# VectorE's edge step in two parts tied to the gathers, with fp32 Q rows, array halves and packed bases

## The diff under test

The Q table holds fp32 rows (64 values) in place of three bf16 parts, and two fp32 products with the identity (128 columns each) turn the four gathered tiles, two tiles at a time. H1 then holds the first two tiles' 256 edges in partitions 0 to 63 and the last two tiles' in 64 to 127, and the P products and the second layer run once per half, on half of the rows or columns of the array. Only P is split into three parts, so seven rounds of splitting remain of fourteen, and the Q table is stored from ScalarE's evictions. Each gather raises a semaphore (`gather_issued`) when GpSimd is through with it. VectorE waits for the first gather of the next batch, runs two compares, the other one-hots and adds; then waits for the third gather and runs the other two compares. The three bases that VectorE reads per batch are packed into one word and unpacked in registers. All four index buffers are loaded ahead of the loop.

```diff
-        q_tab = dram("q_tab", (SCOLS, PARTS * HID), BF16)
+        q_tab = dram("q_tab", (SCOLS, HID), F32)
...
-        w2s = sb("w2s", [HID, HID2], F32)
+        w2s = sb("w2s", [2 * HID, HID2], F32)
...
+        ident = work[:, 7600 - P:7600]
-        r = Region(work[:, :])
-        gat = r.take(SLOTS * TILES * PARTS * HID // 2).bitcast(BF16).rearrange("p (s j k n) -> p s j k n", s=SLOTS, j=TILES, k=PARTS)
+        r = Region(work[:, 0:7600 - P])
+        gat = r.take(SLOTS * TILES * HID).rearrange("p (s c u n) -> p s c u n", s=SLOTS, c=2, u=2)
...
+        H1, H2, H3, CP = banks[0:2], psum[:, 2:4, 0:BATCH // 2], psum[:, 2, BATCH // 2:], banks[6:8]
...
+            def store_table(table, rows, lo, hi, landed_at):
+                sp.dma_start(table[lo * P:hi * P, :].rearrange("(b p) c -> p b c", p=P), rows[:, lo:hi, :]).then_inc(landed_at, 16)
+            sp.wait_ge(s_evac, PQ_AT + 4)
+            store_table(q_tab, qf, 0, 16, s_qtab)
             sp.wait_ge(s_idxd, 16)
-            load_indices(0, 0)
-            load_indices(1, 1)
-            sp.wait_ge(s_pq2, 4)
-            store_table(q_tab, 0, 0, 16, s_qtab)
+            for q in range(SLOTS):
+                load_indices(q, q)
+            sp.wait_ge(s_evac, PQ_AT + 7)
+            store_table(q_tab, qf, 16, BLOCKS, s_qtab)
             sp.wait_ge(s_pq2, 7)
-            store_table(q_tab, 0, 16, BLOCKS, s_qtab)
+            prows = pp[:, :, :, :].rearrange("p b k f -> p b (k f)")
+            store_table(p_tab, prows, 0, 16, s_ptab)
+            store_table(p_tab, prows, 16, BLOCKS, s_ptab)
             sp.wait_ge(s_clear0, 1)
             sp.dma_start(sT[0:80, :], C[0:80, 0:2 * SCOLS].bitcast(F32)).then_inc(s_clears, 16)
             sp.dma_start(C[0:64, T0:TA].bitcast(F32), C[0:64, 0:2 * SCOLS].bitcast(F32)).then_inc(s_clears, 16)
-            sp.wait_ge(s_pq2, 11)
-            store_table(p_tab, 1, 0, 16, s_ptab)
-            sp.wait_ge(s_pq2, 14)
-            store_table(p_tab, 1, 16, BLOCKS, s_ptab)
             sp.wait_ge(s_tab, 16)
             sp.wait_ge(s_rel, 32)
...
-                    load(i, i % 2, (i + 2) % SLOTS)
+                    load(i, i % 2, (i + 2) % SLOTS if i >= 2 else None)
...
-                    G.indirect_dma_start(out=gat[:, q, j, :, :].rearrange("p k f -> p (k f)"), out_offset=None, in_=q_tab,
-                                         in_offset=bass.IndirectOffsetOnAxis(ap=idx[:, q, j:j + 1], axis=0)).then_inc(landed[q], 16)
+                    G.indirect_dma_start(out=gat[:, q, j % 2, j // 2, :], out_offset=None, in_=q_tab,
+                                         in_offset=bass.IndirectOffsetOnAxis(ap=idx[:, q, j:j + 1], axis=0),
+                                         engine_sem=gather_issued).then_inc(landed[q], 16)
...
-                    first_part(0, n)
+                    k = len(groups(n))
+                    A.activation(qf[:, 4 * n:4 * n + k, :], half_of(bank, 0, k), ACT.Copy)
+                    A.activation(part(n, 0), half_of(bank, 1, k), ACT.Copy).then_inc(s_evac, 1)
-                        for i in range(7, 14):
-                            first_part(*HALVES[i])
-                            second_part(i - 1)
-                        second_part(13)
+                        second_part(n)
...
-                A.activation(h1s, H1[s][0:HID, :], ACT.Relu).then_inc(h1_out, 1)
+                A.activation(h1s, H1[s][:, 0:BATCH // 2], ACT.Relu).then_inc(h1_out, 1)
...
-            V.tensor_scalar(tabN[:, :, 0:2], pn, float(HI), None, ALU.mult).then_inc(s_keyN, 1)
+            link(V.scalar_tensor_tensor(out=bmx[:, :], in0=pn[:, :, 0], scalar=float(NEAR - 1), in1=pn[:, :, 1], op0=ALU.mult, op1=ALU.add))
+            V.tensor_scalar(tabN[:, :, 0], bmx[:, :], float(NEAR // 2), None, ALU.add).then_inc(s_keyN, 1)
...
+            third_part(6)
+            dve.wait_ge(s_tab, 16)
+            V.tensor_reduce(flags[:, 0:1], tab[:, :].rearrange("o (g c) -> o g c", c=TABC)[:, :, 3], AX.X, ALU.max).then_inc(flag_set, 1)
+            rows = tab[:, :].rearrange("o (g c) -> o g c", c=TABC)
+            link(V.tensor_scalar(rows[:, 1:, 2], rows[:, 0:BATCHES - 1, 7], 7 + NODE_BITS, None, ALU.logical_shift_left))
+            link(V.tensor_tensor(rows[:, 1:, 2], rows[:, 1:, 2], rows[:, 1:, 0], ALU.bitwise_or))
...
-                                ALU.is_equal)
+                                ALU.is_equal).then_inc(ohC_made[0], 1)
+                if later(i, 2) and j == 0:
+                    dve.wait_ge(cp_done[1], i - 1)
-                if j % 2:
-                    made.then_inc(ohC_made[j // 2], 1)
+                if j == 3:
+                    made.then_inc(ohC_made[1], 1)
-            def load_bases(at, n):
+            def load_word(at):
-                    tab[0:1, bass.ds(at, n)], (mybir.EngineType.DVE,), min_val=0, max_val=(NODES - 1) * HI,
-                    skip_runtime_bounds_check_because=CLAMPED)[1]
+                    tab[0:1, bass.ds(at, 1)], (mybir.EngineType.DVE,), min_val=0, max_val=2 ** 31 - 1,
+                    skip_runtime_bounds_check_because=CLAMPED)[1][0]
-                if later(i, 2):
-                    sums, *counts = load_bases(TABC * (i - 1) - 1, 3)
-                    return (node(sums), *counts)
-                return (None, *load_bases(TABC * (i - 1), 2))
+                word = load_word(TABC * (i - 1) + (2 if later(i, 2) else 0))
+                first = node((word >> 7) & ((1 << NODE_BITS) - 1))
+                second = node(first + (word & (NEAR - 1)) - NEAR // 2)
+                return (node(word >> (7 + NODE_BITS)) if later(i, 2) else None, first * HI, second * HI)
...
                 dve.wait_ge(s_clears, 32)
                 dve.wait_ge(s_clear2, 1)
-            def step(i, s, loads):
+            def beside_gather(count):
+                if count is not None:
+                    dve.wait_ge(gather_issued, count)
+            def step(i, s, loads, first):
                 ahead = loads is not None
-                onehots_s(i, s)
                 if ahead:
+                    beside_gather(first)
+                    onehots_c(i + 1, 1 - s, 0)
+                    onehots_c(i + 1, 1 - s, 1)
+                    onehots_lo(i + 1, 1 - s)
+                    onehots_hi(i + 1, 1 - s)
                     onehots_p(i + 1, 1 - s, loads)
                 if later(i, 1):
                     base = bases_for(i)
+                onehots_s(i, s)
                 if later(i, 2):
                     add_sums(i - 2, base[0])
-                if ahead:
-                    onehots_lo(i + 1, 1 - s)
-                    onehots_c(i + 1, 1 - s, 0)
-                    onehots_hi(i + 1, 1 - s)
-                    onehots_c(i + 1, 1 - s, 1)
                 if later(i, 1):
                     add_count(i - 1, 0, base[1])
                 if ahead:
+                    beside_gather(None if first is None else first + 2)
                     onehots_c(i + 1, 1 - s, 2)
+                    onehots_c(i + 1, 1 - s, 3)
                 if later(i, 1):
                     add_count(i - 1, 1, base[2])
-                if ahead:
-                    onehots_c(i + 1, 1 - s, 3)
             def edges():
                 onehots_p(0, 0, 16)
+                for j in range(TILES):
+                    onehots_c(0, 0, j)
                 onehots_lo(0, 0)
                 onehots_hi(0, 0)
-                for j in range(TILES):
-                    onehots_c(0, 0, j)
...
-                    step(i, i % 2, 16 * ((i + 1) // 2 + 1))
+                    step(i, i % 2, 16 * ((i + 1) // 2 + 1), None)
-                    step(2 * m + 1, 1, 16 * m + 32)
-                    step(2 * m + 2, 0, 16 * m + 32)
-                step(BATCHES - 1, 1, None)
+                    step(2 * m + 1, 1, 16 * m + 32, 8 * m + 9)
+                    step(2 * m + 2, 0, 16 * m + 32, 8 * m + 13)
+                step(BATCHES - 1, 1, None, None)
-                add_sums(BATCHES - 1, node(load_bases(TABC * BATCHES - 1, 1)[0]))
+                add_sums(BATCHES - 1, node(load_word(TABC * BATCHES - 1)))
...
-            pe.wait_ge(s_evac, PRE + 7)
+            pe.wait_ge(s_evac, PRE)
-                for j in range(TILES):
-                    for k in range(PARTS):
-                        last = T.matmul(bank[0:HID, j * P:(j + 1) * P], gat[:, q, j, k, :], identb[:, :],
-                                        start=start and j == 0 and k == 0, stop=not start, skip_group_check=True)
+                for c in range(2):
+                    last = T.matmul(bank[:, c * P:(c + 1) * P], gat[:, q, c, :, :].rearrange("p u f -> p (u f)"), ident,
+                                    start=start and c == 0, stop=not start, skip_group_check=True)
+                return last
+            def rows_p(bank, s, u, windows, start):
+                return T.matmul(bank[u * HID:(u + 1) * HID, 0:BATCH // 2], windows, ohT[:, s, u * 256:(u + 1) * 256],
+                                start=start, stop=False, skip_group_check=True)
```

(110 more changed lines are left out.)

## The computation

```python
h = relu(layernorm(x))
msg = concat([h[dst], h[src] - h[dst]], -1)         # edge_index = (src, dst)
m = relu(relu(relu(msg @ W1 + b1) @ W2 + b2) @ W3 + b3) @ W4 + b4
x = x + segment_sum(m, dst) / max(count(dst), 1)
h = relu(layernorm(x))
# ten rounds: out = 0.9 * segment_sum(w * out[dst], src) + 0.1 * h
```

## Where the time went without the edit

| what | us |
|---|---|
| median of three runs (range) | 1406.99 (1405.17 to 1410.09) |
| the profiled execution: time, span | 1404.02, 1402.2 |
| PE, PEld busy | 1310.0, 946.6 |
| DVE, ACT, POOL busy | 953.4, 630.6, 807.3 |
| gathers of line 479 (POOL): 784, mean 976 ns | 765.5 busy, 250.9 idle before them |
| Q rows turned, line 1205 (PE): 2352, mean 222 ns | 169.6 |
| second layer, line 1232 (PE): 392, mean 646 ns | 221.9 |
| compares of line 833 (DVE): 784, mean 348 ns | 272.8 |
| chain of waits by engine | POOL 36%, PE 25%, issue 18%, DMA 11%, SPq 5% |

### Its profile

The page is one execution under the profiler, slowest core; times in us unless marked ns, Lnnn a source line. Parts: engine busy times, 40 slices in busy tenths (PEclk is TensorE's granted clock), DMA queues, the critical chain, the costliest instruction groups (busy, mean ns, idle before and its releaser), DMA issues.

```text
span 1402.2 us, 45136 instructions
## 1 busy us (share of the span) xinstructions
PE 1310.0 (93%) x15116; PEld 946.6 (68%) x15116; DVE 953.4 (68%) x2694; ACT 630.6 (45%) x1084; POOL 807.3 (58%) x819
## 2 busy tenths in 40 slices
PE   5799999999999999999999999999998899999997
PEld 3466565665556656665555565556557889999997
DVE  8677666666666666666666666666666846667674
ACT  5565555555555555555555555555554810000000
POOL 7577777777777777777777777777760400000000
PEclk8699999999999999999999999999997999999999
DMA  5533333332333333233333333333320000000000
GB/s 123 124 63 62 64 64 62 64 63 62 63 63 63 64 64 63 63 64 63 62 63 63 63 64 62 62 63 64 62 53 13 0 3 3 3 3 3 3 3 14
DMA packets 132435, 71.92 MB, mean 51 GB/s; under 512 B 99760, under 2 KB 118839, under 8 KB 132226
## 3 DMA queue, kind: packets, MB, share of 16 engines
q0 software_dynamic: 25088, 38.59, 13.8%
q1 hardware_dynamic: 106518, 31.84, 10.9%
q10 hardware_dynamic: 764, 0.50, 0.1%
HBM read 64.73 MB, written 4.27 MB: 49 GB/s over the span
## 4 chain that ended last, share of the span: by engine, by line
POOL 36%; PE 25%; issue 18%; DMA 11%; SPq 5%; DVE 3%; ACT 1%; POOLq 0%; DVEq 0%; ACTq 0%
POOL work L479 36%; PE psum L1351 19%; DMA work<-q_tab,idx 6%; SPq L377 4%; DMA idx<-idx_d 4%; PE psum L1205 2%; PE psum L1326 1%; DVE work L986 1%; DMA p_tab<-work 1%; PE psum L1332 1%; DVE C L990 0%; PE psum L1192 0%; SPq L340 0%; ACT C L654 0%; ACT C L556 0%
## 5 line engine op out<-in xcount | busy, mean ns | idle before, releaser
L479 POOL DMA_INDIRECT work<-q_tab,idx x784 | 765.5, 976 | 250.9 <-issue 213.9
L612 ACT ACTIVATE work<-psum 128x500 bf16<-128x500 f32 x392 | 230.2, 587 | 97.2 <-PE psum L1255 76.4
L833 DVE TENSOR_SCALAR work<-iota_c,key 128x500 bf16<-128x500 f16 x784 | 272.8, 348 | 0.1
L1351 PE MATMUL psum<-sT,C 128*128 128x96 bf16 x6250 | 267.7, 207 | 3.2 <-ACT C L654 1.9
L1351 PEld LDWEIGHTS psum<-sT,C 128*128 128x128 bf16 x6250 | 267.3, 98 | 3.6 <-ACT C L654 2.0
L1255 PE MATMUL psum<-work 128*128 128x500 bf16 x784 | 239.7, 373 | 0.0
L812 DVE TENSOR_TENSOR work<-iota_s,relcol 128x256 f32<-128x256 f16 x196 | 83.3, 425 | 205.2 <-PE psum L1246 205.2
L1232 PE MATMUL psum<-work,w2s 64*128 64x512 f32 x392 | 221.9, 646 | 0.0
L1205 PE MATMUL psum<-identb,work 128*64 128x128 bf16 x2352 | 169.6, 222 | 46.2 <-DMA work<-q_tab,idx 41.3
L1246 PEld LDWEIGHTS psum<-work 128*65 128x65 f32 x1568 | 107.7, 138 | 149.2 <-issue 148.6
L1205 PEld LDWEIGHTS psum<-identb,work 128*64 128x64 bf16 x2352 | 139.6, 111 | 94.7 <-DMA work<-q_tab,idx 94.5
(11 more groups left out here) (154 smaller groups left out, 1002.4 us busy)
## 6 DMA issues: line engine op xcount, KB each, us to landing
work<-rel_d SPq DMA_DIRECT2D x196, 96.0 KB
work<-q_tab,idx POOLq DMA_INDIRECT x784
work<-p_tab SPq DMA_DIRECT2D x392, 12.0 KB
idx<-idx_d SPq DMA_DIRECT2D x196, 2.0 KB
sT<-C SPq DMA_DIRECT2D x1, 1000.0 KB, 10.1
C<-C SPq DMA_DIRECT2D x1, 800.0 KB, 12.5
q_tab<-work SPq DMA_DIRECT2D x1, 768.0 KB, 4.7
p_tab<-work SPq DMA_DIRECT2D x1, 768.0 KB, 14.3
```

What stands on the lines that cost most here:

```text
L479: G.indirect_dma_start(out=gat[:, q, j, :, :].rearrange("p k f -> p (k f)"), out_offset=None, in_=q_tab, in_offset=bass.IndirectOffsetOnAx ...
L612: A.activation(cst[:, u, :], CP[u][:, 0:PCOLS], ACT.Copy).then_inc(cst_made[u], 1)
L833: made = V.tensor_scalar(ohC[:, s, j, :], iota_c[:, :], kcol[:, j:j + 1], None, ALU.is_equal)
L1351: last = T.matmul(banks[n][:, o:o + 3 * FEAT], C[:, b * PITCH + m * P:b * PITCH + (m + 1) * P], y3[tp][:, b, :, :].rearrange("p k f -> p ( ...
```

## On the chip

Slower: a run takes 4.7% more time than it did.

The changed kernel took 1473.53 us (median of four runs, 1467.44 to 1476.60) against 1406.08 us before: ratio 1.0467, interval 1.0427 to 1.0507. It is slower by 4.7%.

A forecast was written before the change was run, and what follows sets the result against it. GpSimd's gathers were taken to pace the edge stage. Savings of 12 us from the compares' place, 9 us of setup and 2 us of drain sum to 23 us: 1407 - 23 = 1384 us, range 1363 to 1405.

The forecast's parts named there:

- GpSimd's gathers of Q rows pace the edge stage: Edge stage: GpSimd's gathers set the pace at 1.266 us each, 5.06 us for a batch of four; TensorE is next.
- compares started at a gather's end would bring gathers from 976 toward 940 ns, 12 us in all: VectorE's line 833 compares would fall into the 0.30 us issue and next gather's first part; 60% of 20 us, 12 us.
- the lighter TensorE work is off the pacing chain and keeps TensorE from becoming the next limit: Edge stage: narrower rows, two transposes instead of twelve and array halves stay off the pacing chain; no saving counted.
- an earlier setup saves 9 us: Setup before the gathers: seven three-way splits instead of fourteen and an earlier Q store start the gathers about 9 us earlier.
- the drain behind the last gather shrinks by 2 us: After the last gather: a shorter drain, counted as 2 us of the 23 us sum.
- The rival named with it, 1437 us: Gathers: 0.05 us more issue and two of four at 1.03 us cost 40 us, less 10 of setup; slower 0.11.

## Review

### Why the prediction was wrong

Predicted were 1384 us (1363 to 1405, faster); measured were 1473.53 us, slower by 4.7%.

- **That GpSimd's gathers of Q rows pace the edge stage: right.** The 79 us that 784 gathers took longer, less 11 us of idle time saved before them, are the 68 us by which the last gather ended later; the span grew by 63 us.
- **That compares started at a gather's end would bring gathers from 976 toward 940 ns, 12 us in all: this step failed.** It looked at the two compares alone, which VectorE now starts when the first gather of the next batch has ended. Behind them VectorE runs on without a gap for 1.9 us (low and high one-hots, P compare, one-hots for the sums, two adds), over the start of the third gather. The loop is unrolled into two steps, for even and odd batches. In 34 of the second steps VectorE was on time and started 0.17 us behind the first gather's end; there the third gather began inside the P compare and took 1.78 us. Another 91 batches started late and cost 60 us above 0.94 us a gather, most of it in held gathers too. The prediction had seen that this run is long, but priced it as part of a gain missed, not as a gather held. **The main cause of the slowdown is these held gathers:** 99 of 784 took over 1.4 us and cost 81 us above 0.94 us each. With one register operation more ahead of the compare in the second step, so that it began 0.38 us behind the gather's end, the third gather took 1.03 us and the kernel 1399.5 us (ratio to before 0.9936); with the operation in both steps the compares began at 0.48 to 0.51 us, the fourth gather was held and the kernel took 1528 us. With VectorE's old order and no waits the changed kernel took 1413.6 us, and the new order with its waits, put into the old kernel alone, made it 2.8% slower; no run parts the order from the waits.
- **That the lighter TensorE work is off the pacing chain and keeps TensorE from becoming the next limit: this held only where the gathers were not held, but the lighter work is not the reason for the lower clock.** From 300 to 500 us the granted clock was 0.91 (1.00 before). It was 1.00 with the same light work wherever the gathers were not held (one operation later: TensorE busy 163 of 200 us; old order: 160). The fall is a consequence: in the edge stage the clock fell 35 times to 0.50, each time during or just after a wait of TensorE for rows of 2.0 to 2.9 us, against one fall with the operation added and none with the old order. TensorE's late count products then made VectorE late (86 of the 91 late batches waited for them), into other bad places. Of the 107 us that the changed kernel's gathers took above 0.94 us each, 35 belong to the 34 second steps on time and 60 to the late batches; with the operation added 33 us were left of the 107. The clock alone is not the cure: with filler products at 0.97 the kernel took 1481.7 us.
- **That an earlier setup saves 9 us: nearly right in size;** the gathers began 2.8 us earlier, a wait of 9.15 us for an index load among the first of them was gone, and the idle time before gathers fell by 11.4 us in all. **That the drain behind the last gather shrinks by 2 us:** it was 4.3 us.
- **The rival named with it, 1437 us by 0.05 us more issue for each gather's new semaphore and two gathers in four at 1.03 us: right in direction, wrong in its terms.** The issue took 0.30 us as before; and it was not two gathers in four at 1.03 us, but fewer of them, 99 of 784, held mostly to 1.78 us.

Even in the best place found, with the operation in the second step alone, gathers took 982 ns in the mean, no less than before: over the kernel the compares' place won nothing, and the 11 us gained on the kernel before in the same series (1410.4 us) are about the setup's. The gain that was predicted shows only in the first steps on time, where the compare starts 0.28 us behind the gather's end: 0.96 us a gather against 0.976 before, which over all 784 would be 12 us (an estimate).

The Trainium skill, "SBUF — State Buffer", section "Who interferes with whom", says that VectorE and GpSimd share a pair of SBUF ports, that a VectorE operation in a two-port mode, or one with two SBUF inputs against a GpSimd operation that reads SBUF, contends for it, that whichever issues first has it for the whole instruction, and that the other fully blocks. The trace fits a gather that is blocked and not slowed in part: where VectorE was on time, the third gather took 0.94 or 1.78 us, and the latter ended 0.82 us behind VectorE's end. That these ports are what holds it, no run here shows. The hold lasted longer than one instruction: a gather of the kernel after that began at 439.60 us, inside the P compare, stayed held past the ends of that compare and of two more instructions, until VectorE's run ended. In the old kernel 231 gathers also began inside a count compare (0.98 us in the mean), and none of these took more than 1.08 us; which conditions let a gather in between two instructions stays open.

### What to carry to other kernels

Where an engine's instructions run under another engine's gathers, price the whole run behind a wait, not the instructions that the wait was made for: list what will run at the start of each following gather, and in every unrolled step, since steps of the same code can differ by a register operation. If a wait fixes two engines' phase, a bad place repeats in every batch, so test the kernel at shifted phases before trusting one. A lower granted clock beside a slowdown can be its consequence; the test is a kernel with the same TensorE work and no such waits.

### What was not expected of the hardware

One register operation, put between a wait and the compare behind it, moved that compare by 0.21 us (from 0.17 to 0.38 us behind a gather's end) and the kernel's time by 74 us, 5%. Held gathers come in steps, not gradually: of the 784 after the change, 65% took up to 1.0 us, 40 about 1.2 us and 87 about 1.78 us. Of the 99 that took over 1.4 us, 61 ended some 0.82 us behind the end of VectorE's run, nearly a whole gather, which fits a hold from close to the gather's start; 27 ended some 0.23 us behind it.
